# Attention one-hots move from VectorE to ScalarE, and one head-column sum per group of four visits replaces two

### What does this kernel compute?

```python
def _ga_layer(h, src, dst, Wq, Wk, Wv, Wo, g, b):
    n = h.shape[0]                              # 3125; H = 8 heads, DK = DV = 32
    q = (h @ Wq).reshape(n, H, DK)
    k = (h @ Wk).reshape(n, H, DK)
    v = (h @ Wv).reshape(n, H, DV)
    e = jnp.sum(q[dst] * k[src], axis=-1) / np.sqrt(DK)
    m = jax.ops.segment_max(e, dst, num_segments=n)
    a = jnp.exp(e - m[dst])
    z = jax.ops.segment_sum(a, dst, num_segments=n)
    alpha = a / (z[dst] + 1e-09)
    msg = v[src] * alpha[:, :, None]
    agg = jax.ops.segment_sum(msg, dst, num_segments=n).reshape(n, H * DV)
    return _layer_norm(agg @ Wo + h, g, b)
```

### Which lines change?

The one-hots of the destinations are no longer made by one VectorE comparison per group. ScalarE makes them in two steps: four squares of (relv - iota), one for each visit, into the one-hot buffer (`apart`), and one Relu of 1 minus the square over all 500 columns, in place (`hot`). Both stand in ScalarE's list two groups ahead of the group that uses them: `apart` behind the eviction, `hot` behind the copy of the weights (`keep_z`). The two product buffers become one contiguous buffer; the multiplications stay in two halves, and one sum over head columns of 1024 elements a partition replaces two of 512. That sum waits for both products.

```diff
@@ -193,9 +193,10 @@
     g.vec = sb("vec", [128, 64])
     g.brow = sb("brow", [3, 256])
     g.ones_b = sb("ones_b", [3, 128], BF16)[:, :]
-    g.stage_all = sb("stage", [128, 512])
+    g.stage_ht = sb("stage_ht", [128, 512 + MIX])
+    g.stage_all = g.stage_ht[:, 0:512]
     g.stage = g.stage_all[0:P, :]
-    g.ht = sb("ht", [128, MIX])
+    g.ht = g.stage_ht[:, 512:512 + MIX]
     g.h1 = sb("h1", [128, 2 * MIX])
     g.o_all = sb("o", [128, MIX])
     g.o = g.o_all[0:P, :]
@@ -1750,7 +1751,7 @@
     ring = [g.view(k * GG * ROW if k < 6 else 29290 + (k - 6) * GG * ROW, GG * ROW).rearrange("p (j c) -> p j c", c=ROW)
             for k in range(RG)]
     ohT = [w[0:P, 1024 * n:1024 * (n + 1)].bitcast(BF16) for w in (g.w1, g.w2) for n in range(2)]
-    pr = [g.stage_all[:, 0:2 * D], g.ht[:, 0:2 * D]]
+    pr = g.stage_ht[:, 0:GG * D]
     ms = [g.view(37610, GG * WIDE).rearrange("p (j c) -> p j c", c=WIDE),
           g.h1[:, 0:GG * WIDE].rearrange("p (j c) -> p j c", c=WIDE)]
     score = [g.o_all[:, 500 + 128 * n:628 + 128 * n] for n in range(2)]
@@ -1785,7 +1786,7 @@
     psA = g.ps[:, 7, 196:324]
     eq = [f"got{c}" for c in range(RG)] + [f"rel{c}" for c in range(4)] + [f"linked{c}" for c in range(2)]
     with phase(nc, g, "set", "chain", "one_hot", "picked", "multiplied", "reduced", "turned", "x_kept", "ended", "crossed",
-               "carried", "selected", "shifted", "turned_back", "weights", "factors", "rescaled", "weighed", "f_made", "hot", "z_kept", "zeroed",
+               "carried", "selected", "shifted", "turned_back", "weights", "factors", "rescaled", "weighed", "f_made", "apart", "hot", "z_kept", "zeroed",
                "summed", "evicted", "last", "weights_z", *eq) as (block, s):
         got = [s[f"got{c}"] for c in range(RG)]
         rel = [s[f"rel{c}"] for c in range(4)]
@@ -1835,29 +1836,21 @@
             def multiply(k, between=None):
                 dve.wait_ge(got[k % RG], 16 * GG * (k // RG + 1))
                 if k:
-                    dve.wait_ge(s["reduced"], 2 * k)
+                    dve.wait_ge(s["reduced"], k)
                 for n in range(2):
                     if n and between is not None:
                         rescale(between)
                     dve.wait_ge(s["picked"], 2 * k + n + 1)
-                    V.tensor_tensor(pr[n].rearrange("p (j c) -> p j c", j=2), ring[k % RG][:, 2 * n:2 * n + 2, 0:D],
+                    V.tensor_tensor(pr[:, n * 2 * D:(n + 1) * 2 * D].rearrange("p (j c) -> p j c", j=2), ring[k % RG][:, 2 * n:2 * n + 2, 0:D],
                                     psQ[n].rearrange("p (j c) -> p j c", j=2), ALU.mult).then_inc(s["multiplied"], 1)
             def reduce(k):
                 b, at = k // SG, (k % SG) * GG * HEADS
                 if b >= 2:
                     dve.wait_ge(s["turned"], b - 1)
-                for n in range(2):
-                    dve.wait_ge(s["multiplied"], 2 * k + n + 1)
-                    V.tensor_reduce(score[b % 2][:, at + 16 * n:at + 16 * n + 16], pr[n].rearrange("p (m c) -> p m c", c=DK), AX,
-                                    ALU.add).then_inc(s["reduced"], 1)
-
-            def hot(k):
-                if k >= 2:
-                    dve.wait_ge(s["summed"], 1 + GG * (k - 1))
-                wide = [EP, GG, P]
-                V.tensor_tensor(oh[k % 2].rearrange("p (j n) -> p j n", j=GG), g.iota[:, 0:P].unsqueeze(1).to_broadcast(wide),
-                                g.relv[:, k * GG:(k + 1) * GG].unsqueeze(2).to_broadcast(wide), ALU.is_equal).then_inc(s["hot"], 1)
+                dve.wait_ge(s["multiplied"], 2 * (k + 1))
+                V.tensor_reduce(score[b % 2][:, at:at + GG * HEADS], pr.rearrange("p (m c) -> p m c", c=DK), AX,
+                                ALU.add).then_inc(s["reduced"], 1)
             def weigh(k):
                 b, at = k // SG, (k % SG) * GG * HEADS
@@ -1930,7 +1923,6 @@
                 if n == 1 and b >= 1 and b + 1 < NB:
                     one_hot(b + 1)
                 if k >= LAG - 1:
-                    hot(k - LAG + 1)
                     weigh(k - LAG + 1)
                 if n == 0 and 1 <= b <= NB:
                     shift(b - 1)
@@ -1959,7 +1951,7 @@
                     ins.then_inc(s["picked"], 1)
             def turn(b):
-                pe.wait_ge(s["reduced"], 2 * min(GROUPS, SG * (b + 1)))
+                pe.wait_ge(s["reduced"], min(GROUPS, SG * (b + 1)))
                 if b:
                     pe.wait_ge(s["factors"], b)
                 nc.tensor.transpose(psX, score[b % 2], g.ident[:, :]).then_inc(s["turned"], 1)
@@ -2064,6 +2056,22 @@
                 a = weight_z[b % 2][:, at:at + GG * HEADS].rearrange("p (j h) -> p j h", j=GG)
                 nc.scalar.copy(heads(ms[k % 2])[:, :, :, DK], a).then_inc(s["z_kept"], 1)
+            def apart(k):
+                if k >= 2:
+                    act.wait_ge(s["summed"], 1 + GG * (k - 1))
+                for j in range(GG):
+                    ins = nc.scalar.activation(oh[k % 2][:, j * P:(j + 1) * P], g.iota[:, 0:P], ACT.Square,
+                                               bias=g.relv[:, k * GG + j:k * GG + j + 1], scale=-1.0)
+                ins.then_inc(s["apart"], 1)
+
+            def hot(k):
+                act.wait_ge(s["apart"], k + 1)
+                nc.scalar.activation(oh[k % 2], oh[k % 2], ACT.Relu, bias=1.0, scale=-1.0).then_inc(s["hot"], 1)
+
+            apart(0)
+            hot(0)
+            apart(1)
+            hot(1)
             for k in range(GROUPS + LAG):
                 b, n = k // SG, k % SG
                 chained = 1 <= b <= NB
@@ -2074,8 +2082,13 @@
                     factors(b - 1)
                 if k >= LAG:
                     evict(k - LAG)
+                ahead = LAG <= k < GROUPS + LAG - 2
+                if ahead:
+                    apart(k - LAG + 2)
                 if LAG - 1 <= k < GROUPS + LAG - 1:
                     keep_z(k - LAG + 1)
+                if ahead:
+                    hot(k - LAG + 2)
             act.wait_ge(s["evicted"], LIVE + 2)
             act.wait_ge(s["summed"], LIVE + 1)
             nc.scalar.copy(g.sums_all[:, NT * WIDE:(NT + 1) * WIDE], g.ps[0:P, (NT - 1) % SLOTS, 0:WIDE]).then_inc(s["last"], 1)
```

### Where does the old version spend its time?

How to read it: one execution, slowest core, us unless ns; L and a number is a source line. 1 busy time by engine, 2 the same in 40 slices (tenths; PEclk the granted TensorE clock), 3 DMA queues, 4 the chain that set the end, 5 groups by cost and what they waited for, 6 DMA issues and landing times. The chain is left out here.

```text
span 7079.0 us, 102701 instructions
## 1 busy us (share of the span) xinstructions
PE 5068.2 (72%) x26932; PEld 3754.9 (53%) x26932; DVE 4597.8 (65%) x8931; ACT 2382.0 (34%) x6505; POOL 3981.5 (56%) x4040
## 2 busy tenths in 40 slices
PE   3444577777756777777686768979889886877722
PEld 1334445555534455555465547758667675666611
DVE  8467599999966999999583265474554735211166
ACT  3143155555542555555321322222222221222200
POOL 1566577676646776666007665556555652577710
PEclk9777799999978999999797889989999997888855
DMA  2000477777725777776200223324333242222101
GB/s 42 24 1 5 124 219 213 210 212 212 213 71 152 217 212 213 212 211 189 53 13 8 55 72 95 111 66 116 98 84 111 73 116 74 45 45 58 25 2 58
DMA packets 362052, 766.31 MB, mean 108 GB/s; under 512 B 133276, under 2 KB 189493, under 8 KB 360552
## 3 DMA queue, kind: packets, MB, share of 16 engines
q0 software_dynamic: 232848, 605.63, 31.9%
q1 hardware_dynamic: 128707, 154.57, 7.2%
HBM read 717.16 MB, written 42.74 MB: 107 GB/s over the span
## 5 line engine op out<-in xcount | busy, mean ns | idle before, releaser
L1801 POOL DMA_INDIRECT arena<-kv_rows,visit_src x1616 | 1595.0, 987 | 685.6 <-issue 410.0
L2369 POOL DMA_INDIRECT arena<-piece_rows,visit_src x808 | 799.9, 990 | 555.7 <-PE ps L2431 259.6
L2056 ACT CAST ps<-cat 125x265 bf16 x1616 | 619.5, 383 | 695.5 <-issue 309.7
L923 POOL DMA_INDIRECT sorted<-arena,cat x512 | 542.8, 1060 | 514.1 <-PEq L91 338.5
L1957 PE MATMUL ps<-arena,w 125*128 x4848 | 702.7, 287 | 36.9 <-DVE stage L1843 22.5
L1957 PEld LDWEIGHTS ps<-arena,w 125*128 125x128 bf16 x4848 | 472.0, 99 | 294.2 <-issue 148.2
L2800 POOL DMA_INDIRECT arena<-tab,visit_src x537 | 515.3, 960 | 186.4 <-issue 173.3
L2057 ACT COPY arena<-ps x1616 | 604.5, 374 | 0.5
L1996 PE MATMUL ps<-arena,o 128*125 128x265 f32 x1616 | 506.6, 465 | 131.7 <-DVE ps L1913 74.9
L923 POOL DMA_INDIRECT by_low<-steer x400 | 390.0, 975 | 374.0 <-PEq L91 163.3
L1996 PE MATMUL ps<-h,cat 128*125 128x265 f32 x1616 | 488.5, 425 | 154.5 <-ACT ps L2056 86.0
(11 more groups left out here) (605 smaller groups left out, 10317.8 us busy)
## 6 DMA issues: line engine op xcount, KB each, us to landing
w<-rel SPq DMA_DIRECT2D x102, 500.0 KB
arena<-kv_rows,visit_src POOLq DMA_INDIRECT x1616, 4.1
arena<-rel SPq DMA_DIRECT2D x34, 512.0 KB
arena<-piece_rows,visit_src POOLq DMA_INDIRECT x808
kv_rows<-h SPq DMA_DIRECT2D x50, 250.0 KB
arena<-tab,visit_src POOLq DMA_INDIRECT x537
sorted<-arena,cat POOLq DMA_INDIRECT x512
w<-in_L_mix_W SPq DMA_DIRECT2D x8, 1024.0 KB
```

The lines of the kernel that those rows point to most:

```text
L923: self.nc.gpsimd.indirect_dma_start(self.rows, bass.IndirectOffsetOnAxis(self.places[:, c - self.base:c - self.base + 1], 0), self.values[ ...
L1801: nc.gpsimd.indirect_dma_start(ring[k % RG][:, j, :], None, d.kv, bass.IndirectOffsetOnAxis(g.srcv[:, v:v + 1], 0)).then_inc(got[k % RG], 16)
L2056: nc.scalar.copy(flat[0:P, bass.ds(clean[j], WIDE)], zeros[:, 0:WIDE]).then_inc(s["zeroed"], 1)
L2369: nc.gpsimd.indirect_dma_start(self.rows[v % (self.RG * GG)], None, self.d.pieces, bass.IndirectOffsetOnAxis(g.srcv[:, v:v + 1], 0)).then_ ...
```

### How fast was the old version?

| what | value |
|---|---|
| median of three executions | 7087.35 us (7084.51 to 7087.96) |
| profiled execution, time / span | 7080.84 us / 7079.0 us |
| mean granted TensorE clock of the profiled execution | 0.868 of full speed |
| PE / DVE / ACT / POOL busy, whole span | 5068.2 / 4597.8 / 2382.0 / 3981.5 us |
| stretch 851 to 2045 us (first attention layer): PE / DVE / ACT / POOL busy of 1194.00 us | 914.69 / 1090.35 / 640.67 / 794.05 us |
| stretch 2190 to 3370 us (second attention layer): the same of 1180.00 us | 898.18 / 1072.50 / 622.00 / 805.87 us |

### What was predicted before the run?

The prediction took a loop through ScalarE to pace each batch: 3.2 us added, slack of about 1.1 to 1.6 absorbing some, leaves plus 1.6 us; 102 batches make 163 us, so 7250 us, range 7080 to 7350.

### What happened to the run time?

The changed kernel took 7510.53 us (7491.68 to 7523.57), beside 7085.93 us of the kernel before: a ratio of 1.06, with a 95% interval of 1.0587 to 1.0612, 425 us more. The two profiled spans differ by 435.9 us.

The account below looks back on a forecast made before the run.

Parts of the forecast that it names:

- The loop through ScalarE: In the attention layers' 102 batches, ScalarE's sequence from one weights' exponential to the next sets the pace, 23.02 us per batch.
- The strongest case against it: New work fits ScalarE's idle time; VectorE stays the limit, gaining 0.5 us per group, about 200 us: 6885 us; faster 0.22.
- VectorE's saving becomes waiting: In the attention batches, the comparison taken off VectorE, 0.67 us per group, about 0.6 after overlap, only turns into waiting.
- The slack: Slack in each attention batch absorbs about 1.1 to 1.6 us of ScalarE's added 3.2 us.
- The price of a cycle: ScalarE's added time per eviction cycle: 1.0 us twice and 1.2 before the copy, 3.2 us per batch.
- The Relu and the addresses: On ScalarE, a Relu of 500 columns takes some 0.6 us, part of it hiding the issue time before an eviction.
- The fourth group: At the end of a batch, the last group's added ScalarE work falls into a 3.05 us wait and costs nothing.

### Why the direction was right and the size wrong

A batch is four groups of four visits; there are 51 in each of two layers. For each group ScalarE evicts: it loads addresses, then clears PSUM banks and copies others out. A cycle is the time from one group's eviction to the next one's (three in a batch), and the fourth stretch is the time from the fourth eviction to the exponential that gives the next batch's weights.

The main cause: ScalarE's instruction list paces the first three groups of a batch, and the one-hots lengthened a cycle by up to 1.69 us (the first from 4.14 us to 5.83): 1.17 us are the four squares, 0.50 us the loading of addresses, which moved behind the Relu's wait. The fourth stretch grew too, by 1.15 us a batch, most of it in a piece of TensorE's work that ran at a lower granted clock. With the one-hots on ScalarE and the two sums kept apart the kernel took 7511.31 us, as slow as with the whole change (7510.53); with the one-hots on VectorE and the joined sum it took 7083.23 us against 7081.71 before. The joined sum is worth nothing either way.

- **The loop through ScalarE (right).** The prediction said that a batch is paced by a loop through ScalarE, although VectorE was the engine busy for over 90% of the time and ScalarE for 641 of 1194 us. The strongest case against it was that the new work would fit into ScalarE's idle time. It did not, because most of that idle time was not free: in one batch before (1304.38 to 1327.40 us), of 10.49 us idle on ScalarE, 4.02 ended with the loading of addresses for the four evictions, which the prediction took for small waits, and 3.05 stood at one place, the end of the batch. Taking 0.55 us of squares out of each cycle shortened the cycle by 0.55 us; moving the copy of the weights ahead of the squares, so that TensorE no longer waited for it, changed nothing (7517.97 us).
- **VectorE's saving becomes waiting (right).** VectorE was busy 214 us less over the span; in the first layer its idle time ahead of the multiplications rose from 45 to 247 us.
- **The slack (right).** The prediction took 1.1 to 1.6 us per batch. Three cycles grew by 1.69, 1.34 and 0.46 us; three times 1.69 is 5.07, so 1.58 us was absorbed. It lay in the second and third cycles, which had been 0.35 and 1.29 us longer than the first and are now within 0.06 us of it.
- **The price of a cycle (wrong, the step that failed).** The prediction had 1.0, 1.0 and 1.2 us for the three cycles, 3.2 per batch; it was 5.07. Two terms were too small. The four squares were put at 0.75 us in sequence from a 128-column row that reads PSUM and takes 272 ns; one with a bias column out of SBUF takes 390 ns, and four hold their place for 1.17 us. The Trainium skill, "ScalarE: Activation LUTs", section "Rules for kernel authors", puts an ACTIVATE with a pointer bias at about 0.3 us plus 0.83 ns per element. That gives an estimate of 0.40 us for 125 columns and 0.715 for 500; this case's traces agree, with 0.390 and, for the single square of 500 columns, 0.714.
- **The Relu and the addresses (wrong in the same step).** The prediction let part of the Relu hide the loading of addresses and counted about 0.25 us net. The Relu's length is indeed hidden: cut to 125 columns it took 0.31 us instead of 0.62 and the cycles stayed at 5.83 us. But the Relu waits for the squares, and the loads behind it start only when it does, so that 1.52 us pass from its start to the eviction; before, 1.14 us passed from the copy of the weights (1309.00 to 1310.14), since the loads had started 0.37 us ahead of that copy. The rows of the kernel before, then of the changed kernel; of the loads they give shortest, median and longest duration in ns, and first and last start in us ("q" is the sequencer, the part of ScalarE that works through its list):

```profile
1306.00 0.38 ACT L2056 CAST ps<-cat 125x265 bf16 x1 [1.01 <-PE ps L1996]
...
L2043 ACTq TENSOR_LOAD <-steer x1: 312/312/312, 1308.6 to 1308.6; - x1
...
1309.00 0.25 ACT L2065 COPY arena<-ht 128x32 f32<-128x32 f32 x1
...
1310.14 0.38 ACT L2056 CAST ps<-cat 125x265 bf16 x1 [0.88 <-issue]
```

```profile
1311.71 0.62 ACT L2069 ACTIVATE cat<-cat 128x500 f32<-128x500 f32 x1
...
L2035 ACTq TENSOR_LOAD <-steer x1: 311/311/311, 1311.7 to 1311.7; - x1
...
L2038 ACTq TENSOR_LOAD <-steer x1: 484/484/484, 1312.1 to 1312.1; - x1
...
L2041 ACTq TENSOR_LOAD <-steer x1: 475/475/475, 1312.6 to 1312.6; - x1
...
1313.23 0.38 ACT L2048 CAST ps<-cat 125x265 bf16 x1 [0.89 <-PE ps L1988]
```

In both kernels the eviction follows the start of the first load by 1.51 us (median of the first layer). With 0.12 us from that copy to the Relu the term is 0.50 us (0.12 + 1.52 - 1.14), and 1.17 + 0.50 is 1.67 of the 1.69 us measured. With the loads moved behind the squares, ahead of the Relu's wait, the gap became 0.52 us, the cycle 4.86 and the kernel 7150.45 us. Not all of those 360 us are a loss undone: the first eviction of a batch also came 1.13 us sooner behind the weights (0.48 against 1.61), about 115 us over 102 batches; that gap stood in the kernel before as well, where the move was not tried.
- **The fourth group (wrong).** The prediction let its ScalarE work vanish in a wait of 3.05 us, and in the batch followed here that wait did shrink, to 1.33. Yet the stretch from the fourth eviction to the weights grew from 6.82 to 8.10 us (medians; the means are 6.86 and 8.01). There TensorE adds up a group and then passes on the scan results (`add_up`, `select`), and from the one to the other it took on average 3.74 us instead of 2.77, at a granted clock of 0.52 instead of 0.76. From the eviction to `add_up` it took 0.31 us more, from `select` to the weights 0.13 less.

Put together per batch: 3.2 - 1.6 + 0 = 1.6 us, or 163 us in all, was forecast; measured are 5.07 - 1.58 + 1.15 = 4.64 us by the parts in the first layer, where the mean batch went from 22.67 to 27.24 us, 4.57 more, and 4.29 us more in the second layer, against 425 us in the kernel's time. Of the 3.04 us by which the forecast fell short, the squares are 1.26 (three times 1.17 instead of 0.75), the address loads about 0.6 and the fourth stretch 1.15.

The clock of the fourth stretch, by the windows of one batch before (first fence) and after (second fence); the columns are the stretch and its length, the busy us and instructions of each engine (PE, PEld, DVE, ACT, POOL), then the granted clock, the DMA share and GB/s:

```profile
1320.00:1325.00 5.00, 4.40 (x15) 2.99 (x16) 4.20 (x13) 2.91 (x9) 3.69 (x5) 0.66 0.72 204
```

```profile
1325.20:1330.40 5.20, 4.78 (x13) 3.20 (x14) 3.25 (x10) 3.09 (x10) 1.24 (x2) 0.50 0.29 94
```

The granted clock (PEclk) is 0.66 in the one and 0.50 in the other, the lower of TensorE's two levels, 1.2 of 2.4 GHz. Ahead of the stretch after, TensorE had been idle for 2.19 us, until VectorE gave it the batch's ends; in the batch of the kernel before it had been 1.63 us. Over the 49 batches of the first layer `add_up` to `select` is 2.03 us where the granted clock stayed at the upper level (19 batches before, 1 after) and 3.82 us where it stayed at the lower (1 before, 44 after), with the same instructions. With the Relu cut to a quarter it was 3.17 us on average at a clock of 0.64, with one square in place of four 2.41 us at 0.89, and this is where those two runs gained more than the cycles account for. So the length of this piece goes with the clock, batch by batch and run by run; no run changed the clock alone, so its share of the 1.15 us is read from the traces and not isolated. What pushes the clock down there stays open: the idle time ahead does not tell it, since with one square it was longer than before (1.79 us on average against 1.52) and the clock higher (0.89 against 0.76).

### What carries over to other kernels?

Cost new work on an engine by that engine's own list at the place where it goes: count what stands between the two instructions that pace the loop, its address loads included, before calling idle time free. Work that waits on a semaphore, put ahead of address loads, moves the loads behind the wait; the same work with the loads ahead of it cost 72 us here instead of 425, though about 115 us of the difference come from a gap at the start of each batch, which the kernel before had as well. And where the trace names another engine as what ended an idle time, check whether the gap stays the same in groups where that engine finishes earlier or later: here 1.52 us from the Relu to the eviction in every variant that left the loads at the head of the eviction, whatever TensorE did. Where the trace has rows of the sequencer, they show the loads themselves.

### What did the runs show of the hardware?

- Behind an instruction whose semaphore was still to come, ScalarE's sequencer did not get on with the address loads: the first load started 0.01 us behind the Relu, and the eviction came 1.52 us behind the Relu's start, with four squares ahead of it, with one, and with the Relu at half its length. Past instructions that only had to take their turn it did get on: with the loads listed behind the squares, the first load started at 1317.4 us and the first square at 1317.70. The three loads, of four addresses each, take 0.31, 0.48 and 0.48 us. The Trainium skill, "Perfetto Trace Analysis", section "DVE / Act Engine Instruction (TENSOR_ADD, Activation, etc)", has the sequencer push a waiting instruction into a queue and decode the next. By that the loads would have run during the Relu's wait; these traces show that they did not, and the measurement decides.
- At equal width a Relu with an immediate bias is cheaper than a square with a bias column: 309 against 390 ns at 125 columns, 620 against 714 ns at 500. Which of these, function, bias or the tile that is read, makes the difference was not tried.
- The same eight passes of `add_up`, up to the start of the matmul behind them, took 2.03 us in batches in which the granted clock stayed at the upper of its two levels (2.4 GHz) and 3.82 us in those in which it stayed at the lower (1.2 GHz), both within one run.
